# The last tile's way to its logits rebuilt in a fused Mamba, MLP and stream-mixing kernel

### What is the reference?

```python
x1 = x + layernorm(mamba_and_mlp(layernorm(x)))     # mlp ends in silu(..)*(..) @ down_w.T
xn = layernorm(x1)
r  = xn * rsqrt(mean(xn * xn) + 1.19e-7)
H_res  = sinkhorn(r @ W_res.T + base, 50 rounds, tau=0.1)    # 4x4 for each row
H_pre, H_post = softmax(r @ W_pre.T + base), softmax(r @ W_post.T + base)
H_res  = (1 - g) * I + g * H_res
y      = (sum over n of xn[n] * H_pre[n]) @ W_branch
mixed  = H_res @ xn (streams of 128) + y * H_post
out    = x1 + layernorm(mixed)
```

### Which lines change?

The last tile (7, blocks 14 and 15) gets a front of its own. Its two blocks go in turn from the down product on. TensorE transposes x1 itself and not the normalized streams; the mean is taken out of the logit weights once, so that the product needs no centred input, and the scale of both norms comes as one root of one expression. The streams are made after the transposes. In all tiles the row maximum is taken from the raw logits and the factor 10 and the shift go into ScalarE's Exp; softmax is a chain entry of its own. Blocks 12 and 13 are mixed together by sums in DMA, in buffers of their own. Block 15's products are planned ahead of block 14's `x1 again`. The two last blocks end in centring and one combined operation. In the plan of the other tiles TensorE's transposes stand 0.8 us later, and their followers get more room. In the first part one of two calls of `rms_out(1, 1)` and the low part of w_out leave the entry.

```diff
-                    rms_out(1, 1)
                     for g in range(3):
                         xbc_silu(0, 0, g)
...
-                    dve.wait_ge(wo_hi, 1)
-                    v.scalar_tensor_tensor(wout_lo...)            (now in body, for m == 0)
...
+                    def centre_logit_weights():
+                        dve.wait_ge(wm_done, 1)
+                        means = b_lg[:, 0:NLOG].rearrange("p (o k) -> p o k", o=1).broadcast_to([P, KD, NLOG])
+                        v.tensor_tensor(wlog[:, :, :], wlog[:, :, :], means, ALU.add).then_inc(wl_ready, 1)
...
+                    def last_front():
+                        def out_sum(t):
+                            if t == 0:
+                                dve.wait_ge(hm_in, NA * 16)
+                                dve.wait_ge(last_down, 1)
+                            else:
+                                dve.wait_ge(down_done, NI)
+                            v.tensor_tensor(hm[:, t, :], b_down[t][:, :], hm[:, t, :], ALU.add).then_inc(mo_ready, 1)
...
+                        out_sum(0)
+                        yield 0.65
+                        out_stats(0)
+                        yield 0.6
+                        out_sum(1)
+                        yield 0.6
+                        out_moments(0)
+                        yield 0.15
+                        out_stats(1)
+                        yield 0.65
+                        out_moments(1)
+                        yield 0.15
+                        for t in range(CA):
+                            while now[0] < due["last out scale", t] + 1.0:
+                                yield None
+                            x1(t)
+                            made[t] = now[0] + 0.75
+                            yield 0.66
+                        for t in range(CA):
+                            x1_stats(t)
+                            yield 0.62
...
+                        v.tensor_scalar(xq[:, first:first + CA], xm[:, first:first + CA, 1], 1.0 + EPS_MHC, EPS_MHC * EPS,
+                                        ALU.mult, ALU.add).then_inc(mom_x, 1)
...
+                        for t in range(CA):
...
+                            due["transpose copy", b] = max(due["transpose", b] + 1.1, due.get(("transpose copy", b - 1), 0) + 0.7)
+                            due["logits", b] = max(due["transpose copy", b] + 0.7, due.get(("logits", b - 1), 0) + WARM[0])
...
+                        yield from logits(m)
...
-                    front.append([LAST + 1.4, mlp_out(NA - 1), NA - 1])
+                    front.append([LAST - 2.0, last_front(), NA - 1])
...
     def last_x1_scales(m):                                       (GpSimd)
+                        pool.wait_ge(mom_x, NBLK + 1)
+                        s.done(g.tensor_tensor(xbx[:, pair], xq[:, pair], halfc[:, :], ALU.pow))
...
     def stream_transpose(b):                                     (TensorE)
-                        pe.wait_ge(xn_ready, b + 1)
+                        if b in LATE:
+                            pe.wait_ge(x1_ready, b + 1)
+                        else:
+                            pe.wait_ge(xn_ready, b + 1)
...
-                                at = bank_session(now[0] + 0.5, "transpose", b)
+                                at = bank_session(now[0] + 1.3, "transpose", b)
...
-            MOVED = range(10, 13)
+            MOVED = range(10, 12)
+            PAIR = (NBLK - 4, NBLK - 3)
...
+                    def move_pair():
+                        for b in PAIR:
+                            init_mix(b)
+                        done = {}
+                        for n in range(4):
+                            for b in PAIR:
+                                due["pair product", b, n] = max(now[0] + 0.2, free[0])
+                                free[0] = due["pair product", b, n] + 1.2
+                                due["pair add", b, n] = max(due["pair product", b, n] + 1.7, done.get(b, 0) + 0.1)
+                                done[b] = due["pair add", b, n] + ADD
+                            while due["pair add", b, n] - 1.7 > now[0]:
+                                yield None
+                        for b in PAIR:
+                            while done[b] > now[0]:
+                                yield None
+                            dve.wait_ge(pair_moved[b - PAIR[0]], 64)
+                            yield from mix_stats(b)
...
     def begin_mixing(u):
+                                if b in LATE:
+                                    for n in range(4):
+                                        due["product", b, n] = max(now[0] + 0.2, free[0])
+                                        free[0] = due["product", b, n] + 1.2
...
     def final(b):                                                (blocks 14 and 15)
-                            v.tensor_scalar(mix_of(b), mix_of(b), fm[:, b, 0:1], fr[:, b:b + 1],
-                                            ALU.subtract, ALU.mult).then_inc(fin_n, 1)
+                            v.tensor_scalar(mix_of(b), mix_of(b), fm[:, b, 0:1], None, ALU.subtract).then_inc(fin_c, 1)
...
-                            v.tensor_tensor(mix_of(b), mix_of(b), xs[:, b % XS, :], ALU.add)\
-                                .then_inc(fin, 1)
+                            v.scalar_tensor_tensor(mix_of(b), mix_of(b), fr[:, b:b + 1], xs[:, b % XS, :],
+                                                   ALU.mult, ALU.add).then_inc(fin, 1)
```

More of the change, by code:

```diff
@@ L975, in body @@
                         decay_scores(m, q, 0)
+                        if isinstance(m, int) and m == 0:
+                            wout_low()
                         if nxt2:
@@ L1260, in mamba_mlp_mhc @@
             eye = sb(st, "eye", [P, 4, 4, 4])
+            meanc = sb(st, "meanc", [P, 1])
+            shiftc = sb(st, "shiftc", [P, 1])
             NBLK = TOK // P
@@ L1387, in mamba_mlp_mhc @@
             mix_moved = sem("mixing_products_added_by_dma")
+            pair_ready = sem("pair_mixing_products_ready")
+            pair_moved = [sem(f"pair_block{t}_products_added_by_dma") for t in range(2)]
             mx_step = sem("mixing_steps")
@@ L1416, in scale_steps @@
             def scale_steps(b):
-                return mixed[b] * 4 if b not in LATE else (NBLK - 2) * 4 + (mixed[b] - NBLK + 2) * 2
+                return sum(2 if i in LATE else 4 for i in mixed if mixed[i] < mixed[b])
             def prod_of(b, n):
-                return up_raw[:, n, :] if b in LATE and n >= 2 else prod[:, (shared.index(b) * 4 + n) % 2, :]
+                if b in PAIR:
+                    i = 2 * n + b - PAIR[0]
+                    return up_raw[:, 7 + i, :] if i < 7 else hm[:, 0, :]
+                return up_raw[:, n, :] if b in LATE and n >= 2 else prod[:, n % 2, :]
             def mix_of(b):
+                if b in PAIR:
+                    return up_raw[:, 5 + b - PAIR[0], :]
                 return up_raw[:, b - LATE[0], :] if b in LATE else mix[:, turn[b] % MX, :]
-            MOVED = range(10, 13)
+            MOVED = range(10, 12)
+            PAIR = (NBLK - 4, NBLK - 3)
             def added(eng, k):
@@ L1483, in setup @@
                         dve.wait_ge(b_su, 1)
+                        after(v.memset(meanc[:, :], -1.0 / D))
+                        after(v.memset(shiftc[:, :], SHIFT))
                         after(v.tensor_scalar(sg[:, 1:2], sg[:, 0:1], 1.0, None, ALU.add))
@@ L1551, in x1_sum, with out_stats, out_moments, x1 @@
                         yield 0.25
+                    def last_front():
+                        m, first = NA - 1, LATE[0]
+                        made = {}
+                        def out_sum(t):
[5 more added lines that the diff above has]
+                            v.tensor_tensor(hm[:, t, :], b_down[t][:, :], hm[:, t, :], ALU.add).then_inc(mo_ready, 1)
+                        def out_stats(t):
+                            dve.wait_ge(mom_b, m * CA)
+                            dve.wait_ge(mo_ready, first + t + 1)
+                            v.bn_stats(b6[:, t, :], hm[:, t, :]).then_inc(o_stats, 1)
+                        def out_moments(t):
+                            dve.wait_ge(o_stats, first + t + 1)
+                            v.memset(idles[:, 0:1], 0.0)
+                            v.bn_aggr(bm[:, first + t, :], b6[:, t, :]).then_inc(mom_b, 1)
+                            due["last out scale", t] = now[0] + 0.1
+                        def x1(t):
+                            b = first + t
+                            dve.wait_ge(lnb, m * 3 + t * 2 + 2)
+                            dve.wait_ge(x4_in[m % (XS // CA)], 16 * (m // (XS // CA) + 1))
+                            v.scalar_tensor_tensor(xs[:, b % XS, :], hm[:, t, :], br[:, b:b + 1], xs[:, b % XS, :],
+                                                   ALU.mult, ALU.add).then_inc(x1_ready, 1)
+                        def x1_stats(t):
+                            b = first + t
```

(108 more changed lines are left out.)

146 lines of the change are left out of this document (99 added, 47 removed).

### Where does the old version spend its time?

The page is one execution under the profiler, slowest core; times in us unless marked ns, Lnnn a source line. Parts: engine busy times, 40 slices in busy tenths (PEclk is TensorE's granted clock), DMA queues, the critical chain, the costliest instruction groups (busy, mean ns, idle before and its releaser), DMA issues.

```text
span 954.1 us, 18048 instructions
## 1 busy us (share of the span) xinstructions
PE 790.3 (83%) x5408; PEld 706.3 (74%) x5408; DVE 797.1 (84%) x3837; ACT 432.1 (45%) x1120; POOL 141.2 (15%) x291
## 2 busy tenths in 40 slices
PE   4799999999997898999999999999999999921000
PEld 4688788788775876999998899898899899820000
DVE  6988888898786466479899799798898998999987
ACT  6446556555566444231324622732822643712453
POOL 2123223213121000100102101001011020020221
PEclk9899999999999999999999999999999999955555
DMA  9001011011024254621323222133232232101421
GB/s 338 39 24 67 1 67 66 18 48 44 22 80 186 95 153 137 204 59 57 100 68 100 87 70 101 56 103 98 56 115 93 61 103 76 45 23 23 78 55 45
DMA packets 35877, 77.71 MB, mean 81 GB/s; under 512 B 4304, under 2 KB 6992, under 8 KB 35280
## 3 DMA queue, kind: packets, MB, share of 16 engines
q1 hardware_dynamic: 34064, 73.58, 23.3%
q0 software_dynamic: 1728, 3.15, 1.9%
HBM read 57.31 MB, written 16.25 MB: 77 GB/s over the span
## 4 chain that ended last, share of the span: by engine, by line
PE 33%; DVE 20%; ACT 5%; DMA 3%; issue 3%; POOL 1%; SPq 0%; POOLq 0%; DVEq 0%; ACTq 0%
PE bank L170 20%; PE bank L2251 10%; DVE colv L1708 2%; DVE colv L1705 2%; DVE pm L1711 2%; DVE rowv L1698 2%; DVE pm L1701 2%; DMA down_lo_scr<-dn_lo 2%; DVE rowv L1695 2%; ACT prod L2158 2%; PE bank L2273 2%; DMA dn_raw<-in_down_w 1%; PE bank L2263 1%; DVE th L1495 1%; DVE g_lo L1503 1%
## 5 line engine op out<-in xcount | busy, mean ns | idle before, releaser
L170 PE MATMUL bank<-h_hi,up_hi 128*128 128x256 f32 x448 | 128.5, 287 | 3.8 <-DVE up_lo L1463 3.8
L170 PE MATMUL bank<-h_hi,gate_hi 128*128 128x256 f32 x448 | 127.4, 284 | 0.7 <-PEq L308 0.7
L170 PE MATMUL bank<-h_lo,up_hi 128*128 128x256 f32 x448 | 126.6, 283 | 0.0
L170 PE MATMUL bank<-h_hi,up_lo 128*128 128x256 f32 x448 | 126.6, 283 | 0.0
L170 PE MATMUL bank<-h_hi,gate_lo 128*128 128x256 f32 x448 | 125.4, 280 | 0.0
L170 PE MATMUL bank<-h_lo,gate_hi 128*128 128x256 f32 x448 | 124.9, 279 | 0.0
L2107 ACT CAST g_hi<-th 128x256 fp32r<-128x256 f32 x100 | 40.5, 405 | 136.7 <-DVE th L1495 136.7
L1079 PE MATMUL bank<-u_hi,win_hi 128*128 128x256 f32 x320 | 98.7, 308 | 3.1 <-DVE u_lo L758 1.4
L2100 ACT ACTIVATE th<-bank 128x256 f32<-128x256 f32 x100 | 38.3, 383 | 138.7 <-PE bank L170 138.5
L2251 PE MATMUL bank<-dn_hi,g_hi 128*128 128x512 f32 x224 | 90.6, 404 | 2.7 <-DVE g_lo L1503 2.7
L1079 PE MATMUL bank<-u_hi,win_lo 128*128 128x256 f32 x320 | 91.2, 285 | 0.0
(11 more groups left out here) (232 smaller groups left out, 2125.0 us busy)
## 6 DMA issues: line engine op xcount, KB each, us to landing
dn_lo<-down_lo_scr SPq DMA_DIRECT2D x98, 256.0 KB, 2.7
x_t<-in_x SPq DMA_DIRECT2D x8, 512.0 KB, 4.5
h_scr<-h SPq DMA_DIRECT2D x8, 512.0 KB, 2.6
h2t_scr<-h2t SPq DMA_DIRECT2D x8, 512.0 KB, 2.9
h_first<-h2t_scr SPq DMA_DIRECT2D x8, 512.0 KB, 3.8
hm<-h_scr SPq DMA_DIRECT2D x8, 512.0 KB, 4.4
xs<-in_x SPq DMA_DIRECT2D x8, 512.0 KB, 4.6
gate_raw<-in_gate_w SPq DMA_DIRECT2D x1, 3584.0 KB, 17.4
```

What stands on the lines that cost most here:

```text
L170: ins = t_.matmul(out, wv[:, j, k * P:k * P + P], hv[:, m % 2, k, :], start=(n == 0), stop=(n == 3 * KD - 1))
```

### What were the times without the change?

| | before |
|---|---|
| median of 3 runs | 958.41 us |
| profiled execution, its own time | 955.84 us |
| its span | 954.1 us |
| TensorE busy | 790.3 us (83%) |
| VectorE busy | 797.1 us (84%) |
| ScalarE busy | 432.1 us (45%) |
| last down product of the MLP starts | 835.43 us |
| logits of the last tile read from 852.81 us, its mixers ready at | 937.8 us |

### What happened to the run time?

Faster: a run takes 1.5% less time than it did.

The changed kernel takes 943.0 us (median of 4 runs, 942.33 to 944.38); the kernel before took 957.45 us beside it (median of 4, 956.3 to 959.62). The ratio is 0.9848, 95% interval 0.9825 to 0.9872: 14.5 us faster, where 9 were forecast. The profiled execution's span is 940.6 us against 954.1, a difference of 13.5 us.

| us | before | after | gained so far |
|---|---|---|---|
| last down product starts | 835.43 | 826.17 | 9.3 |
| logits of the last tile read | 852.81 | 837.25 | 15.6 |
| first reduction of the last Sinkhorn chain | 856.45 | 841.87 | 14.6 |
| mixers of the last tile ready (start) | 937.52 | 922.18 | 15.3 |
| end of the span | 954.1 | 940.6 | 13.5 |

What follows compares the result with a forecast made beforehand. The prediction took VectorE, shared by Sinkhorn chains, then the last tile's chain to set the end after the last down product. Terms 3 + 1 + 2 + 2 + 1 = 9 us, 958.4 to 949.4 us, range 944 to 955.

Steps and rivals of the forecast that it cites:

- setup and margins together: Entry and plan: a repeated scale step dropped, w_out's low part out, margins for TensorE's transposes; about 1 us.
- Behind the last product: After the last down product, where VectorE sets the end: terms of 3, 1, 2 and 2 us.
- The setup half of that term: MLP entry: a repeated scale step dropped and w_out's low part gone; about 1 us only together with the margins.
- The front: Last tile, product to logits: read 8 us earlier; chain sharing VectorE leaves net 3, plus about 1 from vanished waits.
- The four sums taken off VectorE: Blocks 12 and 13: four sums of 0.68 us leave VectorE for DMA, about 2 us of chain time.
- The end: Behind the last chain: block 15's products run beside block 14's mixing, 12 us instead of 14, so 2 us.
- The way to slower that the forecast named: Blocks 12 and 13: paired adds in one queue exceed 7 us, not 4.2; four rounds cost 12 us, 961.5; slower 0.06.

### Why the time fell by 14.5 us and not by 9

The time fell for two reasons. One is the rebuilt work behind the last product, some 9 us, about what was forecast for it. The other is the main cause of 14.5 us instead of 9: four constants in the plan that place small products of finished tiles (the transposes of their streams and logits, the branch transposes and the branch products) a little later in TensorE's program, so that its MLP waits less for them. Alone in the kernel before they took it from 956.8 to 951.8 us; without them the changed kernel took 948.3 us instead of 943.0. So they are worth about 5 us of the 14.5, and the forecast had them within a term of 1 us. The two that place the branch transpose and the branch product carry it: alone they took the kernel before from 957.3 to 949.6 us.

- The forecast counted setup and margins together as 1 us. This is the step that failed; its sign was right and its size was not. The margins alone are worth 5.0 us, with the last down product 8.9 us earlier. The trace of before had the price in it: between 396 and 826 us TensorE waited 10.5 us at the small products of finished tiles, 7.2 of them at the branch transposes and products. As each such wait holds up an MLP that TensorE paces, they should have been counted, and the forecast looked only behind the last product.
- Behind the last product the forecast had 8 us. Between the profiled executions the way from the last product to the end went from 118.7 to 114.4 us, 4.2 less. But the margins lengthen this way: with them alone in the kernel before it is 122.3 us. With the margins in both kernels the rebuilt part gives 7.8 us, and with them in neither 9.9 (118.7 to 108.8). The sum of these terms came out close to the forecast; its division did not, as the next points show.
- The setup half of that term cannot be seen. The first transposes of the MLP's entry begin at 322.0 to 323.5 us in the four profiled kernels with the edited first part and at 322.7 to 323.6 in the four without it; the first down product starts at 335.4 to 338.5 us in the former and at 336.1 to 337.0 in the latter. The changed kernel's profiled execution has the earliest of all eight, 1.5 us ahead of before. As the other three with the same first part do not have it, this looks like the execution and not the change, which no run settles.
- The front was counted as 4 us net: 8 us earlier logits, of which the last chain keeps a part since VectorE is shared by three chains. From the last product to the logits it became 6.3 us shorter. With the old front put back the time rose by 3.2 us. Of that, 1.9 us lie behind the last product in the profiled executions: 5.1 up to the chain's end, less 3.2 given back behind it. That not all of the earlier logits would reach the end was right; the 4 us were 1 to 2 too many. The trace shows one more thing in the way, which no run isolates: VectorE waits 3.14 us for the exponentials behind a product and a table load.
- The four sums taken off VectorE were counted as 2 us of chain time. They gave none there. From the last product to the chain's end it is 96.0 us with and without them, as with the earlier chain block 13's sums lie behind its end anyway.
- The end was counted as 12 us instead of 14 behind the chain. Up to VectorE's last operation it went from 14.1 to 15.8 us, up to the end of the span from 16.6 to 18.4. Block 15's products did move to the front (0.3 us behind the mixers instead of 5.4), but the chain now ends before blocks 12 and 13 are summed, and their statistics and last operations moved behind it. With the old mixing put back these 18.4 us were 23.9 and the time 949.4 us instead of 943.0. So paired DMA and product order together are worth 5.4 us (by the profiled executions, behind the chain) to 6.4 us (by the times) in the kernel as it now is, where 4 were counted.
- The way to slower that the forecast named, two adds in one queue taking over 7 us, did not come. The six adds issued from 915.98 to 925.53 followed each other every 1.6 to 2.4 us, so a pair took 3.5 to 4.0 us, where one add of a single block took 3.8 before. The Trainium skill, in "DMA: Bandwidth & Descriptors", section "Two DMAs through the same engine are not ordered", says that descriptors within one queue of an engine start in order but are pipelined; two independent adds at the cost of one agree with it. What did delay them is the queue of GpSimd: the first pair is issued at 912.30, 7.3 us after the mixers of tile 6 and 4.6 us after its products are made, behind block 11's scale steps, which wait for its statistics at 909.65.

Put back one at a time, the parts cost 5.3 (margins), 3.2 (front) and 6.4 us (mixing), 14.9 in all, against 14.5 measured. That the sum comes so close is in part luck: the profiled execution of each of these three kernels lost 2.3 to 3.0 us to the changed kernel's before the first down product, at a granted clock of 0.88 instead of 1.00 from 322 to 336 us, which none of the parts explains.

Shown by runs: the worth of the four constants in both directions, that the branch pair carries it, and, to within the 2 to 3 us by which the entry differed, the worth of front and mixing. The transpose pair costs time in the kernel before, with the branch pair (951.8 us with all four against 949.6) and without it (962.7 against 957.3). Not shown: why. The traces have it that the chain of tile 6 ends 75.5 us behind the last product with the transpose constants, alone or with the branch pair, and 68.6 us behind it without them. That fits work shifted in VectorE's plan from the MLP to the time behind it but was not isolated. With the transpose pair alone the branch transposes also wait 6.8 us instead of 3.2. Whether the transpose constants also cost time in the changed kernel was not tried; nor was the split of the mixing's gain between pairing and product order.

### What carries over to other kernels?

In a stretch paced by one in-order engine, add up its idle time at the small instructions of other work, even if each wait is 1 us and the engine looks full (here it was busy 419.5 of 430 us): moving them behind the next large product costs one constant, and took 7.2 us off the MLP at the branch. Test such constants apart, as one of two that look alike can take back what the other gives (here 7.7 us for one pair, 5.0 for both). Look at the work behind the paced stretch too: the two pairs together moved its end by 8.9 us and the kernel's by 5.3, while the branch pair moved both by 8. And when a dependent chain is made to end earlier, list what was hidden beside it: here 1.8 us of the gain came back as statistics and last operations that had lain inside the chain.

### What did the runs show of the hardware that was not expected?

- Sums of 256 KB by DMA into two blocks in turn follow each other 1.9 us apart on average (five steps from 915.98 to 925.53 in the changed kernel), where the sums into one block, each waiting for the one before, are 3.8 us apart. Two of each, first from the kernel before, then from the changed one:

```profile
879.64 0.88 POOL L2063 DMA_DIRECT2D mix<-prod  x1 [3.00 <-DMA mix<-prod]
883.48 0.87 POOL L2063 DMA_DIRECT2D mix<-prod  x1 [2.96 <-DMA mix<-prod]
...
917.99 0.86 POOL L2264 DMA_DIRECT2D up_raw<-up_raw  x1 [1.16 <-DMA up_raw<-up_raw]
919.59 0.86 POOL L2264 DMA_DIRECT2D up_raw<-up_raw  x1 [0.74 <-DMA up_raw<-up_raw]
```

- The granted clock of TensorE fell at the MLP's entry in three of the eight profiled kernels and not in the others. In all eight the engine had stood idle for 2.50 us before the eight transposes there. They took 1.90 to 1.97 us in the three, and 1.09 us in the five at a clock of 1.00. What made the difference is open.
